# Moving the issue of eight weight loads (w_gate, w_up) from the sync engine's queue to the scalar engine in a fused decoder layer

## What was changed

The eight loads of the quarters of w_gate (`("load", 0, q)`) and w_up (`("load", 1, q)`) become steps of the list and are issued by ScalarE between its own steps. The first now follows the last split of w_qkv, the second the split of the context, the third and fourth stand before and after the first two `energy` steps, and the four of w_up follow `q_out` 2, `q_out` 3 (two of them) and the last `ms` of group 1. SP keeps all else: inputs, stores, stack loads, w_o, x_own, the constants, w_down and the output. The waits that protect the memory that w_up overwrites are made by ScalarE.

```diff
@@ layer_steps
     for c in range(KD):
         do(("x_split", c), ("wv_split", c), ("w_split", c))
+        if c == KD - 1:
+            do(("load", 0, 0))
...
-                do(("wx_split",), ("k_out", 0), ("q_out", 0), ("ctx_split",))
+                do(("wx_split",), ("k_out", 0), ("q_out", 0), ("ctx_split",), ("load", 0, 1))
...
-    do(xproj[0], xproj[1], ("abs", 0, 0), k[1], q[1], ("k_out", 1), ("q_out", 1), energy[0], energy[1], ("abs", 0, 1))
+    do(xproj[0], xproj[1], ("abs", 0, 0), k[1], q[1], ("k_out", 1), ("q_out", 1), ("load", 0, 2), energy[0], energy[1], ("abs", 0, 1), ("load", 0, 3))
...
-    do(("q_out", 2), ("abs", 0, 2), k[3][:1], mt, energy[2], energy[3], k[3][1:2])
+    do(("q_out", 2), ("load", 1, 0), ("abs", 0, 2), k[3][:1], mt, energy[2], energy[3], k[3][1:2])
...
-    do(("k_out", 3), ("q_out", 3), ("abs", 1, 0), ms[0], od[0, 1][:1], ...
-    do(st(0, 1, 2), ms[4], st(0, 1, 3), ms[5], ("o", 0, 0), mt, ...
+    do(("k_out", 3), ("q_out", 3), ("load", 1, 1), ("load", 1, 2), ("abs", 1, 0), ms[0], od[0, 1][:1], ...
+    do(st(0, 1, 2), ms[4], st(0, 1, 3), ms[5], ("load", 1, 3), ("o", 0, 0), mt, ...
@@ sync engine
-            load_weights(0, 0)
             store_stage(0)
-            load_weights(0, 1)
             load_stacks(0)
-            load_weights(0, 2)
             store_stage(1)
-            load_weights(0, 3)
             load_stacks(1)
-
-            wait_full(sp, ("xproj", 0))
-            wait_full(sp, ("xproj", 1))
             store_stage(2)
-            load_weights(1, 0)
             store_stage(3)
-            load_weights(1, 1)
-
             wait_full(sp, ("k", NG - 1))
             wait_full(sp, ("q", NG - 1))
             load_stacks(2)
             load_stacks(3)
             sp.dma_start(wo_raw[:], io["w_o"]).then_inc(wo_loaded, 16)
-            load_weights(1, 2, 3)
@@ scalar engine
+                if kind == "load":
+                    k, q = name[1:]
+                    if (k, q) == (1, 0):
+                        act.wait_ge(split_ready, 2 * KD)
+                        act.wait_ge(v_first_ready, 1)
+                        act.wait_ge(v_split_ready, KD - 1)
+                    if (k, q) == (1, 3):
+                        act.wait_ge(consts_ready, N_CONSTS)
+                        wait_full(act, ("xproj", 0))
+                        wait_full(act, ("xproj", 1))
+                    act.dma_start(raw[k][q], io[("gate", "up")[k]][:, q, :]).then_inc(ffn_loaded[k][q], 16)
```

More of the change, by code:

```diff
@@ L180, in st @@
         return item("st", g, u, j, ring=s_ring)
-    do(xproj[0], xproj[1], ("abs", 0, 0), k[1], q[1], ("k_out", 1), ("q_out", 1), energy[0], energy[1], ("abs", 0, 1))
+    do(xproj[0], xproj[1], ("abs", 0, 0), k[1], q[1], ("k_out", 1), ("q_out", 1), ("load", 0, 2), energy[0], energy[1], ("abs", 0, 1), ("load", 0, 3))
     ms, mt = ms_items(0), item("mt", 0, ring=m_ring)
     do(ms[0], k[2][:1], ms[1], k[2][1:2], ("e_norm", 0), ms[2], k[2][2:], ("e_norm", 1), ms[3], q[2][:2], ("k_out", 2), ms[4], q[2][2:], ms[5])
-    do(("q_out", 2), ("abs", 0, 2), k[3][:1], mt, energy[2], energy[3], k[3][1:2])
+    do(("q_out", 2), ("load", 1, 0), ("abs", 0, 2), k[3][:1], mt, energy[2], energy[3], k[3][1:2])
     ms, mt = ms_items(1), item("mt", 1, ring=m_ring)
     do(st(0, 0, 0), ("e_norm", 2), k[3][2:3], st(0, 0, 1), ("abs", 0, 3), ("e_norm", 3), k[3][3:], st(0, 0, 2), q[3][:2], st(0, 0, 3), item("total", 0, bank=O1), ("scale", 0), q[3][2:])
-    do(("k_out", 3), ("q_out", 3), ("abs", 1, 0), ms[0], od[0, 1][:1], ms[1], ("tern", 0, 0), od[0, 0], st(0, 1, 0), ms[2], st(0, 1, 1), ms[3])
-    do(st(0, 1, 2), ms[4], st(0, 1, 3), ms[5], ("o", 0, 0), mt, aT[0], ("o_out", 0, 0), aT[1], aT[2])
+    do(("k_out", 3), ("q_out", 3), ("load", 1, 1), ("load", 1, 2), ("abs", 1, 0), ms[0], od[0, 1][:1], ms[1], ("tern", 0, 0), od[0, 0], st(0, 1, 0), ms[2], st(0, 1, 1), ms[3])
+    do(st(0, 1, 2), ms[4], st(0, 1, 3), ms[5], ("load", 1, 3), ("o", 0, 0), mt, aT[0], ("o_out", 0, 0), aT[1], aT[2])
     ms, mt = ms_items(2), item("mt", 2, ring=m_ring)
@@ L433, in load_stacks @@
                     sp.dma_start(stacks[2][96:128].bitcast(F32), stacks[0][96:128].bitcast(F32)).then_inc(rows_copied, 16)
-            def load_weights(k, *which):
-                for q in which:
-                    sp.dma_start(raw[k][q], io[("gate", "up")[k]][:, q, :]).then_inc(ffn_loaded[k][q], 16)
-            load_weights(0, 0)
             store_stage(0)
-            load_weights(0, 1)
             load_stacks(0)
-            load_weights(0, 2)
             store_stage(1)
-            load_weights(0, 3)
             load_stacks(1)
-            wait_full(sp, ("xproj", 0))
-            wait_full(sp, ("xproj", 1))
             store_stage(2)
-            load_weights(1, 0)
             store_stage(3)
-            load_weights(1, 1)
             wait_full(sp, ("k", NG - 1))
```

## What the kernel has to compute

```python
x = layernorm(x + attn(x, w_qkv, w_o))            # x (4, 512, 512), causal softmax, 16 heads of 32
# xattn: q = ctx @ Wq.T + bq ; k = ctx @ Wk.T + bk ; a = softmax(q @ k.T) ; out = x @ a.T
x = layernorm(x + xattn(x, ctx, Wq, bq, Wk, bk))  # ctx (4, 512, 256)
# ffn: weight_quant(w): s = 1 / mean|w| ; clip(round(w * s), -1, 1) / s
gate = act_quant(x) @ weight_quant(w_gate).T      # w_gate, w_up (2048, 512)
up = act_quant(x) @ weight_quant(w_up).T
inner = silu(gate) * up
down = act_quant(fwht(inner)) @ weight_quant(w_down).T
x = layernorm(x + down)
```

## Baseline

| | before |
|---|---|
| median of 3 runs | 190.54 us (189.11 to 191.22) |
| profiled execution, its own time | 191.49 us |
| span of the slowest core (core 6) | 189.7 us |
| TensorE busy | 149.1 us, 79% |
| VectorE busy | 124.3 us, 66% |
| ScalarE busy | 93.5 us, 49% |
| share of the chain that ended last: PE / DVE / DMA / SPq / ACT | 37% / 23% / 20% / 8% / 5% |
| HBM read and written by the core | 24.58 MB, 3.67 MB |
| weight quarters w_gate, w_up, median from issue to landing | 11.0 us, 13.3 us |

### Its profile

The page is one execution under the profiler, slowest core; times in us unless marked ns, Lnnn a source line. Parts: engine busy times, 40 slices in busy tenths (PEclk is TensorE's granted clock), DMA queues, the critical chain, the costliest instruction groups (busy, mean ns, idle before and its releaser), DMA issues.

```text
span 189.7 us, 3444 instructions; the slowest of 8 cores (179.5 to 189.7 us)
## 1 busy us (share of the span) xinstructions
PE 149.1 (79%) x1350; PEld 123.8 (65%) x1350; DVE 124.3 (66%) x233; ACT 93.5 (49%) x157; POOL 23.5 (12%) x29
## 2 busy tenths in 40 slices
PE   7483969955998974299596979849898999969980
PEld 7363747834767844167275868638798999858760
DVE  0243648341664795079986779985877778898972
ACT  2325347752169737038178145454754436756220
POOL 4003189000000000002910000010010000000011
PEclk9979999995799999669979699996999999996999
DMA  5999865999999599999507400560000000000002
GB/s 108 161 207 348 293 266 197 249 228 366 315 259 279 185 290 222 200 255 417 217 0 263 183 0 0 180 266 3 0 3 2 3 0 0 3 0 0 3 4 106
DMA packets 9134, 28.85 MB, mean 152 GB/s; under 512 B 1280, under 2 KB 2560, under 8 KB 7424
## 3 DMA queue, kind: packets, MB, share of 16 engines
q1 hardware_dynamic: 9120, 28.64, 50.8%
HBM read 24.58 MB, written 3.67 MB: 149 GB/s over the span
## 4 chain that ended last, share of the span: by engine, by line
PE 37%; DVE 23%; DMA 20%; SPq 8%; ACT 5%; issue 4%; POOLq 0%; POOL 0%; DVEq 0%
DMA stack<-staged_halves 10%; DMA w_raw<-w_qkv 7%; PE bank L1012 6%; DVE rounded L747 5%; PE bank L1044 4%; PE bank L870 4%; PE bank L931 3%; DMA staged_halves<-stage 3%; PE bank L871 3%; PE bank L872 3%; PE bank L969 3%; PE bank L1019 2%; PE bank L1029 2%; SPq L398 2%; SPq L427 2%
## 5 line engine op out<-in xcount | busy, mean ns | idle before, releaser
L709 DVE TENSOR_REDUCE neg_max<-bank 128x1 f32<-128x512 f32 (+1 forms) x24 | 16.2, 689 | 15.7 <-PE bank L933 15.3
L931 PE MATMUL bank<-stack 96*128 96x256 f32 (+1 forms) x32 | 14.5, 495 | 13.4 <-DMA stack<-staged_halves 10.7
L931 PEld LDWEIGHTS bank<-stack 96*128 96x128 f32 x32 | 8.1, 253 | 15.1 <-issue 11.4
L586 ACT ACTIVATE probs_a<-bank 128x512 f32<-128x512 f32 x16 | 9.1, 599 | 13.6 <-PE bank L953 13.5
L951 PE MATMUL bank<-stack 128*128 128x256 f32 x64 | 14.4, 323 | 1.0 <-ACT probs_a L586 0.8
L870 PE MATMUL bank<-xT_lo,wqkv_hi 128*128 128x512 f32 (+1 forms) x32 | 12.4, 387 | 2.2 <-DVE wqkv_lo L650 2.2
L951 PEld LDWEIGHTS bank<-stack 128*128 128x128 f32 x64 | 10.8, 201 | 2.9 <-issue 1.3
L650 DVE TENSOR_TENSOR wqkv_lo<-w_raw,wqkv_hi 128x1024 fp32r<-128x1024 f32 (+1 forms) x5 | 5.7, 1139 | 10.4 <-ACT wqkv_hi L529 10.0
L870 PE MATMUL bank<-wqkv_lo,xT_hi 128*128 128x512 f32 x16 | 7.1, 441 | 6.1 <-POOL wqkv_lo L485 3.5
L872 PE MATMUL bank<-xT_hi,wqkv_hi 128*128 128x512 f32 (+1 forms) x32 | 11.3, 352 | 0.0
L871 PE MATMUL bank<-xT_hi,wqkv_lo 128*128 128x512 f32 (+1 forms) x32 | 11.2, 351 | 0.0
(11 more groups left out here) (169 smaller groups left out, 409.4 us busy)
## 6 DMA issues: line engine op xcount, KB each, us to landing
gate_raw<-gate SPq DMA_DIRECT2D x4, 1024.0 KB, 11.0
up_raw<-up SPq DMA_DIRECT2D x4, 1024.0 KB, 13.3
down_raw<-down SPq DMA_DIRECT2D x4, 1024.0 KB, 6.2
staged_halves<-stage SPq DMA_DIRECT2D x8, 384.0 KB, 4.2
w_raw<-w_qkv SPq DMA_DIRECT2D x4, 512.0 KB, 11.4
stack<-staged_halves SPq DMA_DIRECT2D x8, 256.0 KB, 8.2
stack<-staged_halves SPq DMA_DIRECT2D x4, 384.0 KB, 6.1
x_raw<-x_T SPq DMA_DIRECT2D x4, 256.0 KB, 10.0
```

The source lines that it names most:

```text
L586: act.activation(out, scores, ACT.Exp, scale=SCALE).then_inc(emptied[bank], 1)
L709: dve.tensor_reduce(out, value, AX_X, ALU.max, negate=True).then_inc(emptied[bank], 1)
L931: pe.matmul(out[:, i * n:(i + 1) * n], stack[g][0:96, h, s * P:(s + 1) * P], stack[g][0:96, h, Q:Q + n], start=i == 0, stop=False)
```

## Forecast, written ahead of the run

The first 80 us were taken as bound by awaited transfers: the last w_qkv part and the stacks of groups 0 and 2. Terms: -1.7 - 0.3 + 0.4 + 0.4 = -1.2 us, to 189.3 us, range 185.5 to 193.0 us.

## Timing with the edit

Change in run time: +5.3%.

The kernel takes 201.91 us (median of four runs, 200.17 to 205.65) against 190.88 us before (four runs, 189.11 to 195.13). It is slower, 1.053 times the time, 95% interval 1.039 to 1.067, and outside the predicted range of 185.5 to 193.0 us. Ratios and intervals here are taken from fast runs alone (200.17 and 200.54 us against 189.11, 190.54 and 191.22), since in some executions of any of these kernels the cores of one die run some per cent longer, with a lower granted clock, while the medians are of all runs. The profiled execution took 203.29 us, with a span of 201.3 us on the slowest core (core 1).

What follows compares the result with a forecast made beforehand.

Steps and rivals of the forecast that it cites:

- The first quarter of w_gate leaves the first stretch, 1.7 us gained: In the first 80 us: holding this quarter back until about 26 us speeds the last w_qkv part; 1.7 us gained.
- Quarters 2 and 3 of w_gate go out later and press less on the stack of group 0, 0 and 1 share with its store, 0.3 us gained: At group 0: less pressure on its stack outweighs quarters 0 and 1 sharing DMA engines with its store; 0.3 us gained.
- Two quarters of w_up meet the store of group 3, a hole in the traffic takes 1 MB of them, 0.4 us lost: At group 3's store and group 2's stack: a hole at 60 to 66 us takes 1 MB; the rest loses 0.4 us.
- ScalarE pays about 0.45 us for an issue on the chain: In the dense stretch before the last stage copy: one issue costs ScalarE about 0.45 us; 0.4 us lost.
- The other side: Weights on their own queue slow stores and stacks, 4 us lost at group 2's stack, giving 193 us; slower 0.26.

## Looking back

### Why the prediction was wrong

**The main cause.** The change lets 1 MB weight loads, which nobody waits for yet, run ahead of and beside the small transfers that TensorE waits for. (A store writes the split keys and queries of a group of heads to DRAM, a stack load reads them back, and the scores of the group wait for it.) In the kernel before, one queue kept the next weight quarter behind the store; now a quarter of w_gate goes out just ahead of the store of group 0 and two quarters of w_up just ahead of the store of group 3, and the other quarters of w_gate run beside the stack load. As medians of the eight cores, the store of group 0 went from 3.4 to 8.1 us, the stack load of group 0 from 10.4 to 14.4 us, the store of group 3 from 3.6 to 10.3 us, and the stack load of group 2 from 11.2 to 9.3 us: together 13.6 us more, against 13.9 us in the median span of a core. That the bytes are the cause is shown by cutting the eight loads to a quarter of their bytes in both kernels: 181.54 us for the new arrangement, 181.38 us for the old, where all the bytes gave 201.91 and 190.88 us.

The issues around the store of group 3 show it. In the kernel before (core 6) the sync engine issues both halves of the store, then one quarter of w_up, and the store has landed at 67.2 us (start, duration):

```profile
63.27 0.32 SPq L410 DMA_DIRECT2D staged_halves<-stage  x1
64.17 0.32 SPq L412 DMA_DIRECT2D staged_halves<-stage  x1
64.53 0.46 SPq L437 DMA_DIRECT2D up_raw<-up  x1
67.24 2.22 SPq L427 DMA_DIRECT2D stack<-staged_halves  x5
```

In the kernel after (core 1), ScalarE's queue:

```profile
67.54 0.34 ACTq L529 DMA_DIRECT2D up_raw<-up  x1
...
67.91 0.89 ACTq L529 DMA_DIRECT2D up_raw<-up  x1
...
74.22 0.34 ACTq L529 DMA_DIRECT2D up_raw<-up  x1
```

The sync engine of the same core:

```profile
67.97 0.32 SPq L412 DMA_DIRECT2D staged_halves<-stage  x1
68.88 0.32 SPq L414 DMA_DIRECT2D staged_halves<-stage  x1
83.37 2.21 SPq L429 DMA_DIRECT2D stack<-staged_halves  x5
```

2 MB of w_up go out at 67.5 and 67.9 us, the 0.8 MB of the store at 68.0 and 68.9, another 1 MB of w_up at 74.2; the store has landed only at 83.3 us.

**Order and queue each do it alone.** With the eight loads back on the sync engine's queue but in the new order, the kernel took 200.86 us (196.26 to 207.55): the stores of groups 0 and 3 stayed slow (8.7 and 9.6 us) while the stack of group 0 was quick (8.2 us). With a queue of their own but at the old issue times, it took 206.0 us (201.13 to 208.91): now these stores, whose first half went out about 1 us ahead of the next quarter, took 5.3 and 6.5 us, the stack of group 0 12.9 us, and the stack of group 3 16 us from its last issue. By the median span of the eight cores, averaged over the runs, the kernel before stands at 184.2 us, the new order alone at 193.3 us, the second queue alone at 195.5 us and both together at 195.9 us; the two do not add up. The Trainium skill, page "DMA: Bandwidth & Descriptors", section "Issuing engines are not separate DMA queues", says that DMAs of all issuing engines run on the same 16 DMA engines and interleave, and that issuing from several saves only sequencer time. These runs agree that the transfers interleave and put a price on it: the stores took 5.3 and 6.5 us instead of 3.4 and 3.6. With a quarter of the bytes the two ways of issuing came out within about 1 us of each other.

**The first quarter of w_gate leaves the first stretch, 1.7 us gained: this step failed.** The prediction held that this quarter delayed the last part of w_qkv, seen landing at 25.0 us, and that issuing it later would bring that part forward. The split of the last part of w_qkv began at 21.7 us before and 22.7 us after (medians of the cores; 19.2 to 26.1 and 20.5 to 24.2 us). The 25.0 us on which the step rested was that of one of three late cores. Compared by rank, the three latest cores were earlier by 1.4 to 2.0 us, the size that I forecast, but the others were later, and in three more kernels that held the quarter back the second half of the store of group 0 went out at 27.2 to 27.9 us (medians), against 27.0 before. No gain shows there; whether the late cores owe theirs to the change can't be told from one execution. The reading behind the step was also too generous: of the 5.7 MB moved by 24.75 us x and w_qkv are 4.2 MB, and of the 1.5 MB left up to 1.4 MB can be the constants, the context, its weights and the masks (64, 512, 256 and 512 KB), which the sync engine issues ahead of this quarter in both kernels. Nor did the quarter fill an empty stretch: issued at 23.2 us on core 1, it landed at 29.5 us, after the store of group 0 had begun at 27.6 us. Left at its old time but on a queue of its own, however, the quarter does harm: the second half of the store of group 0 went out at 30.1 us instead of 27.0.

**Quarters 2 and 3 of w_gate go out later and press less on the stack of group 0, 0 and 1 share with its store, 0.3 us gained: this step failed with the wrong sign and is the largest miss.** Store and stack of group 0 cost 4.7 and 4.0 us more, 8.7 us in all. Quarters 2 and 3 did go out later, by 3.7 and 1.9 us (medians of the cores), but the stack load itself went out 4.9 us later, behind the slow store. With w_gate alone on ScalarE the kernel took 199.29 us (193.97 to 200.17), and its median core, 189.3 us, shows 5.1 of the 11.7 us of the loss. I had set the bytes that left the window against those that came and not asked which of them would go first.

**Two quarters of w_up meet the store of group 3, a hole in the traffic takes 1 MB of them, 0.4 us lost: the place was right, the size wrong by a factor of more than ten.** The store costs 6.8 us more, the stack behind it 1.9 us less, 4.9 us in all. The hole could not help: ScalarE issues these quarters behind the last stage copy, and the store waits for that copy too, so weights and store start together. The DMA view of the kernel after, 67 to 92 us in 40 slices of 0.625 us, still has the hole:

```profile
DMA  3022799998997899969898998104988999999895
GB/s 133 10 26 39 170 275 301 301 306 172 303 298 205 254 331 318 342 177 247 359 467 333 411 360 280 52 0 64 113 192 295 238 211 192 216 252 357 170 202 123
```

Up to 69.5 us the engines are nearly idle; from then to 82.6 us they are busy with weights and store together.

**ScalarE pays about 0.45 us for an issue on the chain: small, and right in kind.** The chain after has one such piece, 0.34 us at 58.31 us. From the arrival of stack 0 to the store of group 3 the cores took 19.1 us, before 19.6, so nothing was lost there.

**The other side.** As the strongest way to a slower kernel the prediction named weights on a queue of their own that take the engines from stores and stack loads; it priced this at 193 us and gave slower 26%. It counted 1 MB ahead of one stack. In fact three waits were hit, in two stages, and the new order did it as well as the new queue; the stores, which stood first in the queue before, were hit hardest.

**What stays open.** By what rule the engines divide their time between the two queues. With the weights' rows cut from 8 to 2 KB the stack of group 0 fell from 14.4 to 9.9 us and the store of group 3 from 10.3 to 7.5 us, but the stack of group 2 rose from 9.3 to 13.9 us and the kernel took 203.17 us. The Trainium skill, page "DMA: Bandwidth & Descriptors", section "Queues, rings and completion order", says that each DMA engine takes turns between queues packet by packet. That the waits moved with the length of the rows fits it, but no run here measured the turns, and in that run a part of the weights was also issued later.

### What to carry to other kernels

A single queue is also a priority list: a bulk load issued right behind a small transfer that somebody waits for costs that transfer next to nothing (the store of group 3 took 3.6 us with 1 MB behind it and 3.4 us with a quarter of that), while the same load on another engine's queue brought it to 6.5 us, and 2 MB ahead of it on its own queue to 9.6 us. Before moving a bulk load, look in the timeline for the event that releases it and the event that releases the critical transfer; if they are the same event, the two will collide, and a hole in the traffic that lies ahead of it is of no use. And where a wait of the profiled core carries the sum, read it on all cores first.

### What was not expected of the hardware

The store of group 3 got well under half of the traffic while weights were in flight. Between 69.5 and 82.6 us the slices of core 1 add up to 3.9 MB (the sum of 21 slices, 6210 GB/s, times 0.625 us), which is about the three w_up quarters (3.1 MB) and the store (0.8 MB) together. With an even split of the mean 296 GB/s between the two queues the store would have needed some 5 us (an estimate from these slices); it took 14.4 us from its second issue. The quarters landed at 75.7, 80.1 and 83.9 us and the store at 83.3 us, with the last of them, which had been issued 5 us behind it.

The eight quarters cost the kernel before a good deal too, though there both stores went out ahead of the next quarter: with three quarters of their bytes left out it ran at 181.38 us instead of 191.89.

TensorE's granted clock fell with the longer waits, from 0.91 to 0.78 in the stage that waits for the stack of group 2 and from 0.93 to 0.86 in the one that waits for the stack of group 0 (core 6 before, core 1 after), with the engine idle for more than half of both stages after the change. Behind them no cost shows: in the rest of the kernel PE was busy 91.7 us against 91.3 before.
